# Moving the softmax normalisation of the last attentions from VectorE to ScalarE

**Trace summary.** The page is one execution under the profiler, slowest core; times in us unless marked ns, Lnnn a source line. Parts: engine busy times, 40 slices in busy tenths (PEclk is TensorE's granted clock), DMA queues, the critical chain, the costliest instruction groups (busy, mean ns, idle before and its releaser), DMA issues.

```text
span 3131.2 us, 37100 instructions
## 1 busy us (share of the span) xinstructions
PE 2914.7 (93%) x14360; PEld 2231.4 (71%) x14360; DVE 1751.2 (56%) x3448; ACT 1209.0 (39%) x2736; POOL 752.4 (24%) x364
## 2 busy tenths in 40 slices
PE   8988998998997899999999999999999899999899
PEld 4533444443443698888888888888888788888788
DVE  1138868488894355455565465565465565464442
ACT  1122323222233244445444344444454354353432
POOL 0026646365553111211211111211111111111010
PEclk9988899998998899999999999999999999999999
DMA  4311011020112000101110111110111110110110
GB/s 191 153 53 41 27 52 41 27 73 8 41 54 107 14 28 28 54 28 50 58 41 28 41 41 48 60 41 28 41 41 47 61 41 28 41 41 28 41 43 35
DMA packets 33086, 152.41 MB, mean 49 GB/s; under 512 B 5696, under 2 KB 14912, under 8 KB 18448
## 3 DMA queue, kind: packets, MB, share of 16 engines
q1 hardware_dynamic: 32912, 150.04, 13.8%
HBM read 148.06 MB, written 1.84 MB: 48 GB/s over the span
## 4 chain that ended last, share of the span: by engine, by line
PE 75%; DVE 14%; ACT 7%; issue 3%; DMA 1%; POOL 1%; SPq 0%; ACTq 0%; DVEq 0%; POOLq 0%
PE ps L1040 18%; PE ps L1134 13%; PE ps L1247 5%; PE ps L1249 5%; PE ps L1248 5%; PE ps L1267 3%; PE ps L1265 3%; PE ps L1266 3%; PE ps L1302 3%; DVE scratch L1918 3%; ACT w_hi L1344 2%; PE ps L1174 2%; PE ps L1289 2%; PE ps L1214 2%; DVE pt L951 2%
## 5 line engine op out<-in xcount | busy, mean ns | idle before, releaser
L951 POOL TENSOR_TENSOR w_lo<-raw,w_hi 128x2048 fp32r<-128x2048 f32 (+1 forms) x72 | 313.4, 4352 | 1744.5 <-ACT w_hi L1344 1744.5
L1265 PE MATMUL ps<-ctx_hi,w_hi 128*128 128x376 f32 x1024 | 348.9, 341 | 3.2 <-DVE q_lo L1685 3.2
L1266 PE MATMUL ps<-ctx_lo,w_hi 128*128 128x376 f32 x1024 | 344.2, 336 | 0.0
L1267 PE MATMUL ps<-ctx_hi,w_lo 128*128 128x376 f32 x1024 | 343.6, 336 | 0.0
L1247 PE MATMUL ps<-w_hi,ctx_hi 128*128 128x512 f32 (+1 forms) x768 | 308.0, 401 | 9.1 <-DVE ctx_lo L951 5.5
L1985 POOL TENSOR_TENSOR buf<-buf,r 128x896 f32<-128x896 f32 x128 | 270.3, 2113 | 179.8 <-DVE buf L1833 152.6
L1625 ACT ACTIVATE scratch<-ps,soft 112x376 f32<-112x376 f32 x256 | 147.0, 574 | 407.1 <-DVE soft L1914 406.6
L1248 PE MATMUL ps<-w_lo,ctx_hi 128*128 128x512 f32 (+1 forms) x768 | 304.0, 396 | 0.0
L1249 PE MATMUL ps<-w_hi,ctx_lo 128*128 128x512 f32 (+1 forms) x768 | 303.3, 395 | 0.0
L1833 DVE TENSOR_TENSOR_SCAN buf<-w,ps 128x448 f32<-128x448 f32 x256 | 269.0, 1073 | 9.3 <-PE ps L1214 4.0
L1302 PE MATMUL ps<-pt,v_hi 128*128 128x224 f32 (+1 forms) x768 | 219.0, 320 | 58.7 <-DVE pt L951 58.7
(11 more groups left out here) (277 smaller groups left out, 6132.2 us busy)
## 6 DMA issues: line engine op xcount, KB each, us to landing
raw<-weights SPq DMA_DIRECT2D x72, 1024.0 KB, 4.8
plain<-weights SPq DMA_DIRECT2D x40, 1024.0 KB, 4.8
ctx_raw<-ctxT SPq DMA_DIRECT2D x48, 188.0 KB, 2.4
r<-ctxT SPq DMA_DIRECT2D x3, 752.0 KB, 7.0
k<-ctxT SPq DMA_DIRECT2D x3, 752.0 KB, 9.8
w<-ctxT SPq DMA_DIRECT2D x3, 752.0 KB, 12.5
v<-ctxT SPq DMA_DIRECT2D x3, 752.0 KB, 15.2
x<-xT SPq DMA_DIRECT2D x2, 896.0 KB, 13.8
```

Source lines behind the costliest of these rows:

```text
L951: return e.tensor_tensor(dst, src, hi.bitcast(F32), ALU.subtract)
L1265: e.matmul(ps[:, bank, 0:SP], hi, ctx_pair[0][:, bb, ct, :], start=ct == 0, stop=False)
L1266: e.matmul(ps[:, bank, 0:SP], hi, ctx_pair[1][:, bb, ct, :], start=False, stop=False)
L1267: m = e.matmul(ps[:, bank, 0:SP], lo, ctx_pair[0][:, bb, ct, :], start=False, stop=ct == CT - 1)
```

**Old kernel.**

- median of 3 runs: 3129.46 us (3123.86 to 3132.12)
- profiled execution, its own time: 3133.02 us
- its span: 3131.2 us
- granted TensorE clock, mean: 0.968
- TensorE busy: 2914.7 us (93%)
- VectorE busy: 1751.2 us (56%)
- ScalarE busy: 1209.0 us (39%)
- GpSimd busy: 752.4 us (24%)
- chain that ended last: PE 75%, DVE 14%, ACT 7%, issue 3%

**Computes.**

```python
qh = (q_in @ wq + bq).reshape(b, q_len, H, K)
kh = (kv_in @ wk + bk).reshape(b, t, H, K)
vh = (kv_in @ wv + bv).reshape(b, t, H, K)
kh = jnp.concatenate([kh, jnp.broadcast_to(bias_k, (b, 1, H, K))], axis=1)
vh = jnp.concatenate([vh, jnp.broadcast_to(bias_v, (b, 1, H, K))], axis=1)
logits = jnp.einsum('bqhk,bthk->bhqt', qh, kh) / scale
weights = jax.nn.softmax(logits, axis=-1)
ctx = jnp.einsum('bhqt,bthk->bqhk', weights, vh).reshape(b, q_len, H * K)
return ctx @ wo + bo
```

**Change tried.** The multiplication of the probabilities by the reciprocal of their sum leaves VectorE (`tensor_scalar`) and becomes a ScalarE `activation` with a scale per partition, behind the Exp in ScalarE's order. In `turn`, ScalarE's two copies of the transposed probabilities (128 x 224 and 120 x 112) become one of 128 x 336, and VectorE's two subtractions likewise. The third chunk has 120 rows, so the merged operations also cover eight rows that nothing reads afterwards.

```diff
 # scalar: score
                 e.activation(probs[t % 3], ps[0:L, 3 + t % 2, 0:SP], ACT.Exp, bias=st[:, 1:2], scale=SCALE3,
                              accum_out=st[:, 2:3]).then_inc(*EXP3.mark(t))
+                q.wait_ge(*INV3.at(t))
+                e.activation(probs[t % 3], probs[t % 3], ACT.Copy, scale=st[:, 3:4]).then_inc(*PROB3.mark(t))
 # scalar: turn
-                n = CH[2][1]
-                e.activation(pt[:, 0:2, 0, :], ps[:, bank, 0:2 * L].rearrange("p (c q) -> p c q", q=L), ACT.Copy)
-                e.activation(pt[0:n, 2:3, 0, :], ps[0:n, bank, 2 * L:3 * L].rearrange("p (c q) -> p c q", q=L),
-                             ACT.Copy).then_inc(*PT_HI.mark(t))
+                e.activation(pt[:, :, 0, :], ps[:, bank, 0:3 * L].rearrange("p (c q) -> p c q", q=L), ACT.Copy).then_inc(*PT_HI.mark(t))
 # vector: score
                 q.wait_ge(*EXP3.at(t))
                 e.reciprocal(st[:, 3:4], st[:, 2:3]).then_inc(*INV3.mark(t))
-                q.wait_ge(*INV3.at(t))
-                e.tensor_scalar(pr, pr, st[:, 3:4], None, ALU.mult).then_inc(*PROB3.mark(t))
 # vector: turn
-                minus(e, pt[:, 0:2, 1, :], ps[:, bank, 0:2 * L].rearrange("p (c q) -> p c q", q=L), pt[:, 0:2, 0, :])
-                minus(e, pt[0:n, 2:3, 1, :], ps[0:n, bank, 2 * L:3 * L].rearrange("p (c q) -> p c q", q=L),
-                      pt[0:n, 2:3, 0, :]).then_inc(*PT_LO.mark(t))
+                minus(e, pt[:, :, 1, :], ps[:, bank, 0:3 * L].rearrange("p (c q) -> p c q", q=L), pt[:, :, 0, :]).then_inc(*PT_LO.mark(t))
```

More of the change, by code:

```diff
@@ L1909, in score @@
                 t = SCORES[group, bb, h]
-                src, st, pr = ps[0:L, 3 + t % 2, 0:SP], soft3[0:L, 4 * (t % 4):4 * (t % 4) + 4], probs[t % 3]
+                src, st = ps[0:L, 3 + t % 2, 0:SP], soft3[0:L, 4 * (t % 4):4 * (t % 4) + 4]
                 q.wait_ge(*SCORE.at(t))
@@ L1916, in score @@
                 e.reciprocal(st[:, 3:4], st[:, 2:3]).then_inc(*INV3.mark(t))
-                q.wait_ge(*INV3.at(t))
-                e.tensor_scalar(pr, pr, st[:, 3:4], None, ALU.mult).then_inc(*PROB3.mark(t))
             def turn(group, bb, h):
                 t = SCORES[group, bb, h]
-                bank, pt, n = 5 + t % 2, pt_both[t % 2], CH[2][1]
+                bank, pt = 5 + t % 2, pt_both[t % 2]
                 q.wait_ge(*PT_HI.at(t))
-                minus(e, pt[:, 0:2, 1, :], ps[:, bank, 0:2 * L].rearrange("p (c q) -> p c q", q=L), pt[:, 0:2, 0, :])
-                minus(e, pt[0:n, 2:3, 1, :], ps[0:n, bank, 2 * L:3 * L].rearrange("p (c q) -> p c q", q=L),
-                      pt[0:n, 2:3, 0, :]).then_inc(*PT_LO.mark(t))
+                minus(e, pt[:, :, 1, :], ps[:, bank, 0:3 * L].rearrange("p (c q) -> p c q", q=L), pt[:, :, 0, :]).then_inc(*PT_LO.mark(t))
             def weigh(group, bb, h):
```

**After the run.** Run time went up by 1.2%.

The kernel became slower, as forecast: 3165.9 us in the median (3164.41 to 3166.49, 4 runs) against 3126.66 us before (3123.66 to 3132.12), a ratio of 1.0121 with a 95% interval of 1.0107 to 1.0135, or some 39 us. The kernel before was timed several times: 3129.46 us is the median of the 3 runs ahead of the prediction, 3126.66 us of 4 runs beside the kernel after, and 3127.42 us of 13 runs beside the experiments.

What follows compares the result with a forecast made beforehand. TensorE was taken to set the pace, held up only by late turned probabilities. New waits of 54 us less 26 us removed made it 28 us slower, 3157 us, range 3108 to 3185 us; slower by over 0.3% given 0.60.

Steps and rivals of the forecast that it cites:

- TensorE sets the pace: Where the change acts, TensorE was held up only by turned probabilities late for the weighing: 63 waits, 55.4 us in all.
- the loop between VectorE and ScalarE: In an item with key, weighing, turning and score: grows from 3.17 to 3.87 us, about 0.3 us longer than TensorE's item.
- The gain: VectorE's multiplications held up by GpSimd's weight splitting: half of 53 us excess, some 26 us of TensorE waits, removed.
- The loss: Run of eight scores with a copy of weights: about 3.4 us new waits per group, 16 x 3.4 = 54 us.
- The strongest other side: Lags between pieces hide the longer loop, the 26 us gain remains: 3104 us; faster by over 0.3% given 0.26.
- The merged copies: ScalarE's merged copies of the turned probabilities shorten the loop between ScalarE and VectorE by some 0.05 us.
- The rival: Set up for the experiments: ScalarE's later, slower probabilities (0.61 for 0.42 us) hold up turning, or merging; no chance given.

**Why the prediction was right, and what it mis-sized.**

The main cause of the 39 us (3126.66 to 3165.9 us): ScalarE works through its list in order, and the multiplication was put directly behind the Exp, ahead of the next key's copy, for which VectorE then waits. With the same instructions on the same engines, and the multiplication merely taken up later in ScalarE's order, behind that copy, the kernel took 3087.35 us instead of 3165.9 us. So the place in the order costs 78.5 us, all of the 39 us that the change lost and as much again.

- The prediction said that TensorE sets the pace in these attentions, and is held up where turned probabilities come late for the weighing. That held for the kernel before, and the loss reaches TensorE by the same way, since VectorE, late from waiting for the key's copy, makes the low part of the turned probabilities late too: after the change TensorE's weight loads waited 110.1 us for them instead of 82.9 us, and in the item read from the traces, one with key, weighing, turning and score, TensorE starts its weighing 3.88 us after the one ahead instead of 3.53 us, at the pace of the loop between VectorE and ScalarE.
- This loop, from one maximum to the next, was forecast as 3.17 - 0.42 + 0.56 + 0.56 = 3.87 us, less 0.05 us for the merged copies; the trace has 3.88 us. The multiplication takes 0.61 us on ScalarE, and VectorE idles 1.14 us in that item for the key's copy behind it. That such a delay alone makes the kernel slower was shown by a ScalarE copy of the same size that nothing reads, added to the kernel before in the same place: 3213.04 us, 86 us slower.
- The gain was forecast as half of the 53 us that VectorE loses while its multiplications are held up, 26 us. The mechanism was right, the size too small: with the multiplication left on VectorE, in a form that GpSimd does not hold up, the kernel took 3092.86 us, 34.6 us less than before. The long ones probably cost more than that, since this form takes 604 ns each, against 417 ns; with the multiplication taken off VectorE and put late in ScalarE's order the gain was 40.1 us. In the trace of the kernel before, all 31 multiplications that began during a weight split of GpSimd took 2.29 to 2.67 us and ended 0.2 us after it; the other 225 began outside one and took 0.42 us. The Trainium skill, on the page "SBUF — State Buffer", section "Who interferes with whom", says that `tensor_scalar` can take the port pair that VectorE and GpSimd share, and then one of the two blocks for a whole instruction, but not in the form that also writes out its accumulator. Both parts agree with these traces: in the accumulating form, 32 began during a split, and all took 0.60 us.
- The loss was forecast as 54 us, 3.4 us for each of 16 groups, put down to the one run of eight scores with a copy of weights in it; the prediction gives no working for the 3.4. The loss is 78.5 us, or 4.9 us per group. This is the term with the larger error. Taken from the maxima of one group (the changed kernel minus the kernel with the multiplication put off, counted from the end of the group ahead), VectorE is 3.64 us late at the end of the run of eight, close to the 3.4, then 3.50 us at the end of the first run of four, and 4.50 us at the end of the group. So what was left out, in this group, is the last run of four scores, which also has a copy of weights in it. In the group ahead of it, TensorE waits 1.4 us in that run (at 2116.44 us), where the kernel before waited 0.63 us (at 2101.08 us).
- The two errors, 24 us in the loss and 14 us in the gain, partly cancel, so the sum came out at 28 us of the measured 39 us: that it lies this near is in part luck. The strongest other side, that the lags between pieces would hide the longer loop, did not come about: the longer loop puts VectorE back by up to 0.8 us with each score of a run, and a key's twelve matmuls, behind which TensorE asks for the turned probabilities, take only 2.1 us.
- The merged copies were given 0.05 us per item and play no part at the end: alone they took 3126.77 us against 3127.42 us.

The rival, that the multiplied probabilities leave ScalarE too late for the turning, is refuted as the cause by the same run that shows the main cause. With the multiplication put off, they come later still, TensorE waits only 4.6 us for them (5.6 us in its weight loads), and the kernel is faster than before.

The Trainium skill ("Perfetto Trace Analysis", section "Optimizing Scalar/DVE Operations") advises that moving work from VectorE to ScalarE may make sense where VectorE is saturated. Here VectorE was busy for 56% of the span, so that condition was not met. The move pays, by 40 us against the kernel before, only once it stands where ScalarE would have been idle, and 34.6 us can be had without any move, by the form that GpSimd does not hold up.

**What to carry to other kernels.**

Before an operation moves to a less busy engine, write down that engine's order around it: an instruction that waits for another engine's answer holds up everything behind it, so put it behind the copies that the other engine is waiting for, as late as its own reader allows. Add up the whole loop between the two engines and compare it with the pace of the bottleneck; runs of such items matter, not the mean busy share. And where a group's mean is far above its minimum, look at what the long ones overlap with: another form of the same instruction may be the cheaper change.

**What was not expected of the hardware.**

A VectorE multiplication that is 45% slower when undisturbed (604 instead of 417 ns) made the kernel 34.6 us faster, because none of the 32 that began during a weight split of GpSimd was held up by it. And the idle time of TensorE's matmuls in the profile hid much of the loss: their wait for the turned probabilities rose by 11 us, while the span of the profiled execution grew by 32.5 us. Of that, 14.5 us show as busy time, for the same 14360 matmuls. The weight loads (27 us more waiting) and the distance between starts (3.53 to 3.88 us) showed the change of pace.
